# Perceiver layer: more key tiles weighted in split passes, with the output parts kept in the split exponentials' buffers

**Profile.** How to read it: one execution, slowest core, us unless ns; L and a number is a source line. 1 busy time by engine, 2 the same in 40 slices (tenths; PEclk the granted TensorE clock), 3 DMA queues, 4 the chain that set the end, 5 groups by cost and what they waited for, 6 DMA issues and landing times.

```text
span 660.1 us, 11648 instructions
## 1 busy us (share of the span) xinstructions
PE 633.9 (96%) x3766; PEld 522.6 (79%) x3766; DVE 454.8 (69%) x1009; ACT 430.3 (65%) x926; POOL 412.3 (62%) x382
## 2 busy tenths in 40 slices
PE   8899899999999999999999999999889999999997
PEld 7787778888897888888888888888645998888753
DVE  4544586786768677866867786677877589656632
ACT  4565587656956784876578477747843489777640
POOL 1571088739846983886498378828943269986530
PEclk9899999999999999999999999999998999999999
DMA  9511002101010210101020101101650686466000
GB/s 302 181 33 65 0 5 94 65 2 68 28 66 1 97 66 0 65 33 65 1 97 9 56 2 65 65 2 64 267 243 1 219 318 251 153 247 274 35 0 17
DMA packets 14508, 59.76 MB, mean 91 GB/s; under 512 B 2112, under 2 KB 7104, under 8 KB 8560
## 3 DMA queue, kind: packets, MB, share of 16 engines
q1 hardware_dynamic: 14448, 59.01, 24.2%
HBM read 58.75 MB, written 0.26 MB: 89 GB/s over the span
## 4 chain that ended last, share of the span: by engine, by line
PE 74%; DVE 9%; POOL 6%; issue 5%; ACT 5%; DMA 1%; SPq 0%; DVEq 0%; POOLq 0%; ACTq 0%
PE bank L1264 16%; PE bank L1266 16%; PE bank L1265 16%; PE bank L1374 9%; PE bank L1469 4%; POOL xn L592 4%; PE bank L1511 3%; DVE cacc L1180 2%; PE bank L1327 2%; DVE top L1006 2%; PE bank L1574 2%; PE bank L1388 1%; DMA pe_in<-in_ctx_t 1%; PE bank L1272 1%; DVE pe_in L1022 1%
## 5 line engine op out<-in xcount | busy, mean ns | idle before, releaser
L1264 PE MATMUL bank<-wkv_hi,kv_hi 128*128 128x256 f32 x544 | 155.4, 286 | 2.8 <-DVE junk L979 2.6
L592 POOL TENSOR_TENSOR xn<-xn,pe_in 128x512 f32<-128x512 f32 x112 | 152.2, 1359 | 8.8 <-ACT pe_in L755 4.5
L1266 PE MATMUL bank<-wkv_hi,kv_lo 128*128 128x256 f32 x544 | 153.8, 283 | 0.0
L1265 PE MATMUL bank<-wkv_lo,kv_hi 128*128 128x256 f32 x544 | 153.5, 282 | 0.0
L749 ACT ACTIVATE pe_in<-bank,k_rs 128x512 f32<-128x512 f32 x136 | 93.2, 685 | 89.5 <-DVE top L1006 74.8
L1264 PEld LDWEIGHTS bank<-wkv_hi,kv_hi 128*128 128x128 f32 x544 | 103.2, 190 | 8.4 <-DVE junk L979 3.5
L1006 DVE SCALAR_TENSOR_TENSOR top<-bank,k_rs,top 128x512 f32<-128x512 f32 x128 | 95.5, 746 | 17.5 <-PE bank L1266 15.9
L1265 PEld LDWEIGHTS bank<-wkv_lo,kv_hi 128*128 128x128 f32 x544 | 103.3, 190 | 4.7
L552 POOL TENSOR_TENSOR wx_lo<-wx_raw,wx_hi 128x512 fp32r<-128x512 f32 x60 | 80.6, 1345 | 39.3 <-ACT wx_hi L694 38.5
L1266 PEld LDWEIGHTS bank<-wkv_hi,kv_lo 128*128 128x128 f32 x544 | 103.3, 190 | 0.0
L755 ACT ACTIVATE pe_in<-pe_in 128x512 f32<-128x512 f32 x136 | 85.8, 635 | 21.2 <-DVE pe_in L1022 21.2
(11 more groups left out here) (182 smaller groups left out, 1288.4 us busy)
## 6 DMA issues: line engine op xcount, KB each, us to landing
w_in<-in_w_xbc SPq DMA_DIRECT2D x12, 1024.0 KB, 7.0
wx_raw<-in_wq SPq DMA_DIRECT2D x8, 1024.0 KB, 4.9
wx_raw<-in_wo SPq DMA_DIRECT2D x8, 1024.0 KB, 4.8
w_in<-in_w_gate SPq DMA_DIRECT2D x8, 1024.0 KB, 5.0
w_in<-in_w_out SPq DMA_DIRECT2D x8, 1024.0 KB, 5.0
wkv_raw<-in_wkv SPq DMA_DIRECT2D x8, 512.0 KB, 3.4
pe_in<-in_ctx_t SPq DMA_DIRECT2D x7, 512.0 KB, 8.9
gate<-in_norm_w SPq DMA_DIRECT2D x1, 2048.0 KB, 7.2
```

What stands on the lines that cost most here:

```text
L592: nc.gpsimd.tensor_tensor(xn[:, :], before, pe_in[:, j, :], ALU.add).then_inc(sum_ok, 1)
L1264: nc.tensor.matmul(dst, a_hi, b_hi, start=start, stop=False)
L1265: nc.tensor.matmul(dst, a_hi, b_lo, start=False, stop=False)
L1266: return nc.tensor.matmul(dst, a_lo, b_hi, start=False, stop=stop)
```

**Starting point.**

| what | number |
|---|---|
| time, median of 3 (lowest to highest) | 660.54 us (660.34 to 660.63) |
| the profiled execution: its time, its span | 661.8 us, 660.1 us |
| TensorE busy | 633.9 us, 96% |
| VectorE busy | 454.8 us, 69% |
| ScalarE busy | 430.3 us, 65% |
| GpSimd busy | 412.3 us, 62% |
| chain that ended last | TensorE 74%, VectorE 9%, GpSimd 6%, ScalarE 5%, issue 5%, DMA 1% |

**Reference program.**

```
x = x + xattn(layernorm(x), ctx)       # the change acts here
x = x + attn(layernorm(x))             # a state-space block
x = x + ffn(layernorm(x))              # linear with LoRA
# xattn: 128 latents, 2048 context rows + 128 latent rows as keys and values,
# 32 heads in 8 groups of 4 (one key/value head a group), head size 128
q, k  = rms_norm(latents @ Wq), rms_norm(kv @ Wk)
probs = softmax(q @ k.T / sqrt(128))   # 512 query columns x 2176 keys a group
out   = (probs @ (kv @ Wv)) @ Wo       # all in float32
```

**Modification.** Tiles 3 to 16 become split, 14 of 17, in groups 1 to 5; in group 0 tiles 5 to 16 (12), in group 6 tiles 3 to 9 (7). Split weightings go from 56 to 89. The buffers for plain values go from 26 to 24 and those for split values from 14 to 22. Room is made by dropping the scratch tile of the query squares and the two tiles of the output's parts, which now use the first high buffer and the low buffer of the exponentials. For this the first two split tiles of a group wait for the output projection of the group before.

```diff
-SPLIT_TILES = (3, 5, 7, 9, 11, 13, 15, 16)
-VALUE_SLOTS, SPLIT_SLOTS = 26, 14
+SPLIT_TILES = tuple(range(3, TILES))
+VALUE_SLOTS, SPLIT_SLOTS = 24, 22
...
-        q_junk = asb("q_junk", [P, HPG, HD], mybir.dt.bfloat16)
         q_tmp = asb("q_tmp", [P, HPG, HD])
-        o_hi = asb("o_hi", [P, SW], F32R)
-        o_lo = asb("o_lo", [P, SW], F32R)
+        o_hi, o_lo = e_hi[0], e_lo
...
         def splits(g, j):
-            return g < GROUPS - 1 and j in SPLIT_TILES
+            if g == GROUPS - 2:
+                return j in SPLIT_TILES and j < 10
+            return g < GROUPS - 2 and j in SPLIT_TILES and (g > 0 or j > 4)
...
-                    last = nc.scalar.activation(q_junk[:, h, :], small_bank[:, h * HD:(h + 1) * HD], ACT.Square, scale=HD ** -0.5,
+                    last = nc.scalar.activation(q_tmp[:, h, :], small_bank[:, h * HD:(h + 1) * HD], ACT.Square, scale=HD ** -0.5,
...
                     if k > 2:
                         act.wait_ge(pv_done, split_tile(k - 2) + 1)
+                    if g and split_tile(k - 1) // TILES < g or k > 2 and split_tile(k - 2) // TILES < g:
+                        act.wait_ge(wo_done, HPG * g)
                     hi_part(e_hi[k % 2][:, :], pe_in[:, j, :], e_hi_ok)
...
                 if k > 1:
                     dve.wait_ge(pv_done, split_tile(k - 1) + 1)
+                if g and split_tile(k - 1) // TILES < g:
+                    dve.wait_ge(wo_done, HPG * g)
                 lo_part(e_lo[:, :], pe_in[:, j, :], e_hi[k % 2][:, :], e_lo_ok)
```

**Effect.** The edit hardly moved the run time (+0.41%).

| | before | after |
|---|---|---|
| time, median (lowest to highest) | 660.44 us (658.45 to 662.24, 20 runs) | 662.73 us (661.68 to 666.06, 20 runs) |
| profiled execution: time, span | 661.8, 660.1 us | 663.57, 661.8 us |
| TensorE busy in the span | 633.9 us | 629.1 us |
| VectorE busy in the span | 454.8 us | 495.7 us |

The ratio of the times is 1.0041, with a 95% interval of 1.003 to 1.0051: the kernel became slower by 2.7 us (0.0041 x 660.44; the medians are 2.3 us apart). TensorE has 4.8 us less busy time, and the time went up all the same.

What follows compares the result with a forecast made beforehand. The prediction took TensorE to set the pace in the middle groups, busy 59.84 of 60 us. Its sum was 660.5 - 5.3 (shorter weightings) + 2 (added waits) = 657.2 us, between 654.8 and 661.5 us.

Steps and rivals of the forecast that it cites:

- The gain: TensorE's weightings: split holds the chain 0.70 us, plain 0.86; 0.16 us a tile over 33 tiles, 5.3 us at most.
- VectorE's load: Groups 1 to 5: six more split tiles add about 8 us, taking VectorE from 44 to about 52 of 60 us.
- The step with little cover: Tile 9, without keys and values: only the scores and a transposition cover the next low part of the exponentials.
- The waits for the output projection at a group's start: First split tiles of a group: next to no cost, since the first split tile comes three tiles later.
- the wait in step 9: Tile 9: TensorE waits for the next tile's low part of the exponentials, 0.3 to 0.6 us a group.
- all added waits: Split weightings waiting for late low parts, in tile 9 and elsewhere: 2 us more than the 4.0 us before.
- The strongest way to a slower kernel: Single low buffer: TensorE waits 0.1 us at nearly every one of 89 split tiles, 9 us, for 664 us; slower 0.18.

**Why the prediction was wrong.**

It forecast 657.2 us, and the kernel took 662.73 us, slower than before (660.44 us) instead of faster.

**What held.** The gain is there. A split weighting puts the next matmul off by about 0.70 us, a plain one by 0.86, and 33 tiles changed over: 5.3 us. With tile 10 alone put back to plain the kernel took 654.94 us, 0.64% less than the kernel before, so the rest of the change pays. VectorE's load came out as forecast, about 51 of 60 us. The step with little cover was found too: step 9, in which TensorE makes no keys and values and has little to do but the weighting and the scores. The waits for the output projection at a group's start, which the prediction took to be next to nothing, cost nothing that shows in the time from one group's row maxima to the next's.

**What failed.** The step that failed is the wait in step 9. The prediction looked for it at the next weighting, for the low part of the exponentials, put it at 0.3 to 0.6 us a group, and sized all added waits at 2 us, on top of 4.0 us before. No split weighting waited for its low part in the changed kernel. What TensorE needs first at the end of step 9 is another product of VectorE: the low part of four key tiles, without which it may not transpose the last key tile. VectorE works its instructions off in order, and the change put a new one ahead of that product: the low part of tile 10, which waits until tile 9 has been weighted (0.90 us idle), takes 0.90 us, and is followed by the values' low part, the square sums and the keys' low part. In group 2 this took VectorE from 231.0 to 233.8 us, 2.8 us, and TensorE had only the weighting and the scores of tile 9 to do, 1.4 us.

**The main cause.** TensorE's wait for the keys' low part in step 9, 1.46 us in a middle group and 9.7 us in all where the kernel before had 0.4 us, outweighs the 5.3 us. It is tile 10 and not the number of tiles. With that tile alone plain again the wait was 0.33 us in a middle group and the kernel took 654.94 us, 7.8 us less (6.9 us by the two ratios to the kernel before). The kernel before with tile 10 split in addition took 668.22 us, 1.32% more than without, from a wait of 1.26 us a group. The changed kernel with tile 13 plain instead of tile 10 kept 1.45 us of wait and took 663.3 us. In a middle group the account is 6 x 0.16 = 0.96 us gained, 1.46 us lost, 0.50 us net, and the time from the row maxima of group 2 to those of group 3 grew from 59.71 to 60.32 us. No run changed the order alone, with the keys' low part put ahead of that of tile 10.

The Trainium skill, PSUM — Partial Sum Buffer, section "Engine vs sequencer instructions", says that VectorE's queue is strictly first in, first out. The trace agrees: the keys' high part was ready at 232.30 us, and their low part started at 233.15, behind the low part of tile 10.

**The strongest way to a slower kernel, as the prediction put it,** was a tight loop of weighting and subtraction through the single low buffer, with 0.1 us at each of 89 split tiles. The side was right and half of the mechanism: the single buffer does hold VectorE up, 33.6 us in all against 7.8 us before. But TensorE does not pay at each tile; the keys and values of the other steps cover it. It pays once a group. With a second low buffer, and 13 split tiles a group, the wait once a group was 0.91 us in place of 1.46 us, and the kernel took 657.71 us. So 0.55 us of the wait went with the buffer. The low part of tile 10 then started without delay, but took 1.72 us in place of 0.90 us, 1.16 us of it beside a subtraction of GpSimd's (what that does is told in the last section), and still stood ahead of the keys.

**The size.** From the first group's row maxima to the eighth's the profiled kernel lost 4.3 us (411.53 - 407.19). The wait and the gain alone don't make that up: 9.7 - 0.4 - 5.3 = 4.0 us, less the 4.0 us for which split weightings waited before and no longer do, is about 0. Those four waits were at tile 3 of group 0 and at tiles 13, 15 and 16 of group 6, which are plain after the change; the prediction counted them as staying. Three more terms show in the two profiles. The granted clock fell in group 0, where the wait was longest (1.80 us): a mean of 0.91 from 100 to 120 us, so (1 - 0.91) x 20 = 1.8 us of TensorE's time. In group 6, whose last seven tiles are plain, TensorE waits 1.64 us for GpSimd's running sum of the exponentials. These two make 3.4 of the 4.3 us. Behind that wait the granted clock fell again, to 0.62 from 484 to 486 us and 0.50 from 486 to 488 us, where it was 1.00 before the change. TensorE was busy for 2.00 and 1.16 us there, so this can have cost up to 1.3 us (an estimate: 0.38 x 2.00 + 0.50 x 1.16), enough for the rest. Ahead of the first maxima and behind the eighth the kernel was 1.1 and 1.5 us shorter than before. No run here tells what those two are due to, though before the change the clock was at a mean of 0.91 from 20 to 40 us and after it at 1.00.

**What to carry to other kernels.**

Before work is added to an engine that others wait for, list what stands behind the new instruction in that engine's order, and which of it the busiest engine needs next; the price is paid there, and not where the new result is used. A mean load (51 of 60 us) says little: look for the step in which the busiest engine has least to do, and leave that step out of the change. Here one tile a group decided between 0.64% faster and 0.41% slower.

**What the runs showed of the hardware.**

A wait of TensorE may cost more than its length. In the changed kernel and in the one with tile 13 plain the transposition in group 0 waited 1.80 and 1.78 us, and the granted clock then fell to the lower level, 1.2 GHz, for a short while: passes of 256 columns started 0.21 us apart, where they start 0.12 us apart at 2.4 GHz. In the other four kernels, where that wait was 1.26, 0.91, 0.68 us and none, the mean stayed at 1.00. The length alone does not tell, for in the changed kernel waits of 1.46 us in groups 1 to 3 and of 1.62 us in group 4 brought no fall. At the end of group 6, however, the four kernels that wait 1.61 to 1.64 us for GpSimd's sum all fell to the lower level behind it, and the two without that wait kept 1.00 there. The rows of group 0, first for the changed kernel and then for the one with tile 10 plain:

```profile
100.00:120.00 20.00, 18.20 (x104) 15.98 (x103) 15.53 (x30) 16.16 (x43) 18.12 (x18) 0.91 0.08 27
```

```profile
100.00:120.00 20.00, 19.32 (x122) 16.89 (x121) 16.47 (x33) 16.69 (x44) 18.11 (x18) 1.00 0.09 27
```

That the wait made the clock fall is inferred from these six profiles; no run changes the wait alone in that group.

The same subtraction of 128 x 512 took 0.68 us when one operand came from a PSUM bank (680 to 685 ns, the low part of the output), and 0.68 to 1.82 us when both came from SBUF (the low part of the exponentials, median 1.14 us). What lengthens it is what GpSimd is doing when it begins. Of the 457 low parts of exponentials in the six traces, the 93 that began while GpSimd was idle or in an instruction on 128 x 4 elements or fewer took 0.67 to 0.69 us. Of the 352 that began with more than 0.15 us left of one of GpSimd's 128 x 512 instructions, 351 ended 0.53 to 0.57 us after that instruction did. So the price of such a low part can be read from GpSimd's schedule, and an earlier start gains nothing while GpSimd is in such an instruction. The Trainium skill, SBUF — State Buffer, section "SBUF: two separate sides", says that a VectorE instruction with two inputs in SBUF and a GpSimd one that reads SBUF lock each other out of a shared pair of ports. The traces agree, by the 351 of 352; no run here held GpSimd still.
